# Transposed exponentials of a graph attention layer: moved by DMA and VectorE where TensorE turned them

**Profile.** One profiled execution on the slowest core, in us unless ns is written; L12 is line 12 of the kernel. 1 busy time (PEld: TensorE's weight loads), 2 busy tenths in 40 slices (PEclk: granted clock), 3 DMA queues, 4 the chain that ended last, 5 costly groups with the idle time before them and its releaser, 6 DMA issues.

```text
span 1283.7 us, 23174 instructions
## 1 busy us (share of the span) xinstructions
PE 1266.4 (99%) x7224; PEld 1097.1 (85%) x7224; DVE 696.6 (54%) x1384; ACT 481.2 (37%) x741; POOL 421.0 (33%) x958
## 2 busy tenths in 40 slices
PE   8999999999999999999999999999999999999997
PEld 8888888888888888888888888888888888888886
DVE  6756666555666954454445444544454445444544
ACT  6433333333334633433343334333433343334333
POOL 0377777777777201112111211111111111111111
PEclk9999999999999999999999999999999999999999
DMA  7676666666655763333333333333333333333320
GB/s 253 211 231 221 218 215 219 218 229 223 220 186 162 221 192 95 111 99 102 98 111 98 102 98 110 98 102 98 110 99 102 99 110 98 103 99 109 98 96 9
DMA packets 78985, 182.09 MB, mean 142 GB/s; under 512 B 8336, under 2 KB 37520, under 8 KB 78960
## 3 DMA queue, kind: packets, MB, share of 16 engines
q1 hardware_dynamic: 74400, 169.31, 41.8%
q0 software_dynamic: 4560, 12.46, 2.7%
HBM read 160.76 MB, written 20.97 MB: 142 GB/s over the span
## 4 chain that ended last, share of the span: by engine, by line
PE 96%; DVE 1%; ACT 1%; issue 1%; DMA 1%; SPq 0%; DVEq 0%; ACTq 0%
PE o_bank L426 19%; PE o_bank L535 18%; PE s_pair L366 10%; PE s_pair L368 10%; PE s_pair L367 10%; PE o_bank L428 9%; PE o_bank L537 9%; PE t_bank L522 9%; PE t_bank L452 0%; DMA adj_ring<-in_adj 0%; DVE z_stage L722 0%; ACT x1T_split L630 0%; DVE x1T_split L722 0%; PE t_bank L400 0%; DMA x_raw<-in_xT 0%
## 5 line engine op out<-in xcount | busy, mean ns | idle before, releaser
L535 PE MATMUL o_bank<-rhs_split,pT_split 128*128 128x512 f32 x1024 | 371.8, 403 | 0.0
L426 PE MATMUL o_bank<-rhs_split,a_split 128*128 128x512 f32 x1024 | 362.0, 399 | 0.0
L852 DVE CUSTOM_DVE_ANT_0 scores<-s_pair,adj_ring 128x1024 f32<-128x1024 f32 x128 | 156.7, 1224 | 358.5 <-PE s_pair L368 332.3
L679 ACT ACTIVATE pT_split<-t_bank 128x512 fp32r<-128x512 f32 x256 | 139.1, 596 | 501.3 <-PE t_bank L522 501.2
L428 PE MATMUL o_bank<-rhs_split,a_split 128*128 128x256 f32 x1024 | 287.5, 281 | 0.0
L537 PE MATMUL o_bank<-rhs_split,pT_split 128*128 128x256 f32 x1024 | 285.3, 279 | 0.0
L969 POOL TENSOR_TENSOR newton_a<-guess 128x1 f32<-128x1 f32 x63 | 38.3, 608 | 710.4 <-DVE guess L718 710.4
L426 PEld LDWEIGHTS o_bank<-rhs_split,a_split 128*128 128x128 f32 x1024 | 192.4, 188 | 47.8
L535 PEld LDWEIGHTS o_bank<-rhs_split,pT_split 128*128 128x128 f32 x1024 | 192.2, 188 | 38.1
L608 ACT ACTIVATE a_split<-a_raw 128x1024 fp32r<-128x1024 f32 x128 | 135.5, 1061 | 212.5 <-DMA a_raw<-in_adjT 152.1
L368 PE MATMUL s_pair<-x1T_split,z_tile 128*128 128x512 f32 x512 | 201.8, 394 | 0.0
(11 more groups left out here) (103 smaller groups left out, 1088.4 us busy)
## 6 DMA issues: line engine op xcount, KB each, us to landing
a_raw<-in_adjT SPq DMA_DIRECT2D x128, 512.0 KB, 5.9
adj_ring<-in_adj SPq DMA_DIRECT2D x128, 512.0 KB, 4.0
z_scratch<-z_stage SPq DMA_DIRECT2D x32, 256.0 KB, 3.2
z_tile<-z_scratch SPq DMA_DIRECT2D x32, 256.0 KB, 4.2
x_raw<-in_xT SPq DMA_DIRECT2D x8, 512.0 KB, 4.1
resid<-in_x SPq DMA_DIRECT2D x32, 128.0 KB, 2.3
x_scratch<-normed POOLq DMA_DIRECT2D x32, 128.0 KB, 2.2
x_bv_scratch<-x1b POOLq DMA_DIRECT2D x32, 128.0 KB, 2.8
```

The costliest lines, as they stand in the source:

```text
L426: pe.matmul(o_bank[slot][:, :], a_split[:, slot, c, HI, cols], rhs_split[:, jt, :, :], start=(jt == 0), stop=False)
L535: pe.matmul(o_bank[slot][:, :], pT_split[:, piece % 4, HI, k, :], rhs_split[:, jt, :, :], start=(jt == 0), stop=False)
L679: act.activation(pT_split[:, c % 4, HI].rearrange("p w n -> p (w n)"), t_bank[c % 2][:, :], ACT.Copy).then_inc(pT_hi, 1)
L852: dve.tensor_tensor_reduce(out=scores[:, slot, c * SCW:(c + 1) * SCW], in0=s_pair[c % 2].rearrange("p b n -> p (b n)"), in1=adj_ring[:, c ...
```

**Old kernel.**

| what | value |
|---|---|
| time, median of 3 runs | 1285.2 us (1278.24 to 1285.77) |
| the profiled execution | 1285.56 us, span 1283.7 us |
| busy, TensorE matmuls | 1266.4 us, 99% of the span |
| busy, VectorE | 696.6 us, 54% |
| busy, ScalarE | 481.2 us, 37% |
| busy, GpSimd | 421.0 us, 33% |
| moved by DMA | 182.09 MB, mean 142 GB/s |
| granted TensorE clock | 0.999 of full |

**Reference program.**

```python
agg = adj @ x
x   = layernorm(x + relu(agg @ W.T + b))        # layer 0

q, k, v = x @ Wq.T + bq, x @ Wk.T + bk, x @ Wv.T + bv
a   = q @ k.T / sqrt(256) + adj + adj           # 4096 x 4096
x   = layernorm(x + softmax(a, axis=-1) @ v)    # layer 1
```

**Patch.** The exponentials of a chunk go by DMA from `scores` to a new buffer `dealt`, both in SBUF: quarter a (of four) of the chunk's columns, from all 128 rows, lands on the 32 partitions from 32a. The four transfers are issued by SyncE in the order 0, 2, 1, 3; `dealt` holds two chunks. VectorE's 32x32 block transposition then writes the chunk into `pT` (one chunk). ScalarE makes the high parts from `pT`; the low part of the first half of a chunk is made by GpSimd, of the second half by VectorE. The rows of a tile and the nodes are reordered on the host and in access patterns so that the blocks fall right; row sums and a constant per row are brought into the new order by one small matmul each. TensorE's order is now: scores of chunk 0, `attend` of the tile behind for chunk 2, scores 1, `attend` behind 3, the sums, scores 2, `attend` 0, scores 3, `attend` 1.

SyncE, dealing (new), and its order in a step:

```diff
+            def deal(t, slot, c):
+
+                if not isinstance(t, int) or SC * t + c >= DR:
+                    hold(sp, "sync", pT_raw, SC * t + c + 1 - DR)
+                hold(sp, "sync", p_ready, SC * t + c + 1)
+                for a in (0, 2, 1, 3):
+                    sp.dma_start(dealt[a * S:(a + 1) * S, c % DR],
+                                 scores[:, slot, c * SCW + a * AW:c * SCW + (a + 1) * AW]).then_inc(p_dealt[c], 16)
+
             def feed(i, slot, again, ahead=2):
 
                 t = 2 * i + slot
+                deal(t, slot, 0)
...
+                deal(t, slot, 1)
                 if ahead >= 1:
-                    for c in range(AR, SC):
-                        sp.wait_ge(s_ready, SC * (t + 1) + c - AR + 1)
-                        load_adj(t + 1, c)
+                    sp.wait_ge(s_ready, SC * (t + 1) + 1)
+                    load_adj(t + 1, 2)
+                deal(t, slot, 2)
+                if ahead >= 1:
+                    sp.wait_ge(s_ready, SC * (t + 1) + 2)
+                    load_adj(t + 1, 3)
+                deal(t, slot, 3)
                 if ahead >= 2:
                     for c in range(AR):
-                        sp.wait_ge(s_ready, SC * (t + 2) + c - AR + 1)
+                        sp.wait_ge(s_ready, SC * (t + 1) + c + 3)
                         load_adj(t + 2, c)
```

TensorE:

```diff
                                             lambda part: z_tile[:, slot, part, h, :],
-                                            lambda part: x1T_split[:, h, part, c * SCW + b * BANK:
-                                                                   c * SCW + (b + 1) * BANK],
+                                            lambda part: x1T_split[:, h, part, :].rearrange(
+                                                "p (c w a j) -> p c a w j", c=SC, w=WC, a=QUADS, j=S
+                                            )[:, c, b * QUADS // 2:(b + 1) * QUADS // 2, :, :],
...
-            def turn(t, slot, c):
-
-                pe.wait_ge(p_ready, SC * t + c + 1)
-                for piece in range(PP * c, PP * (c + 1)):
-                    need(pe, pT_ready, HC * t + piece - 1)
-                    for k in range(GT):
-                        jt = piece * GT + k
-                        done = pe.transpose(t_bank[piece % 2][:, k * P:(k + 1) * P],
-                                            scores[:, slot, jt * P:(jt + 1) * P], ident[:, :])
-                    done.then_inc(p_turned, 1)
+            def move_sums(t, slot):
+
+                pe.wait_ge(p_ready, SC * (t + 1))
+                need(pe, sum_found, t - 1)
+                pe.matmul(t_bank[slot][:, 0:SC], to_tile[:, :], row_sum_of[:, slot, :],
+                          start=True, stop=True).then_inc(sum_moved, 1)
...
+                if not last:
+                    score(*ahead, 0)
...
+                    attend(*behind, 2)
+                if not last:
+                    score(*ahead, 1)
...
+                    attend(*behind, 3)
+                move_sums(t, slot)
+                if not last:
+                    score(*ahead, 2)
+                attend(i, slot, 0)
+                if not last:
+                    score(*ahead, 3)
+                attend(i, slot, 1)
```

ScalarE, order in a step:

```diff
-                for c in range(HC):
-                    pT_hi_part(t, c)
-                if not last:
-                    for c in range(SC):
-                        exp(t + 1, 1 - slot, c)
+                exp(t, slot, 0)
+                if not first:
+                    for c in range(HC - PP, HC):
+                        pT_hi_part(t - 1, c)
+                exp(t, slot, 1)
+                exp(t, slot, 2)
+                exp(t, slot, 3)
+                pT_hi_part(t, 0)
...
```

VectorE, and GpSimd's share of the low parts:

```diff
+            def transpose_p(t, c):
+
+                chunk_ready(dve, t if c else t - 1, (c - 1) % SC)
+                dve.wait_ge(p_dealt[c], 16 * QUADS * (t + 1))
+                dve.transpose(pT[:, :, :].rearrange("p w (q i) -> p q w i", q=QUADS),
+                              dealt[:, c % DR].rearrange("p q (w i) -> p q w i", i=S)
+                              ).then_inc(pT_raw, 1)
...
+                if not first:
+                    pT_lo(t - 1, 3)
+                if not last:
+                    add_adj(*ahead, 0)
...
+                transpose_p(t, 0)
+                pT_lo(t, 0)
+                if not last:
+                    add_adj(*ahead, 1)
+                transpose_p(t, 1)
+                if not first:
+                    residual(*behind)
+                    residual_stats(*behind)
+                pT_lo(t, 1)
+                if not last:
+                    add_adj(*ahead, 2)
+                transpose_p(t, 2)
+                pT_lo(t, 2)
+                if not last:
+                    add_adj(*ahead, 3)
+                    whole_max(t + 1, 1 - slot)
+                invert_sum(t, slot)
+                transpose_p(t, 3)
...
+            def pT_lo(t, c):
+
+                pool.wait_ge(pT_hi, HC * t + PP * c + 1)
+                pool.tensor_tensor(pT_split[:, PP * c % 4, LO], pT[:, 0:GT],
+                                   pT_split[:, PP * c % 4, HI].bitcast(F32), ALU.subtract).then_inc(pT_lo_pool, 1)
```

More of the change, by code:

```diff
@@ L44 @@
 HC = N // BANK
+S = 32
+QUADS = P // S
 AR = 2
+AW = SCW // QUADS
+WC = AW // S
 PP = HC // SC
+CT = TILES // SC
+DR = 2
 EPS = 1e-5
@@ L59, with two_layers @@
 AX_X = mybir.AxisListType.X
-def two_layers(nc, xT, x, adjT, adj, w0T, wq, wk, wvT, b0, bq, bk, bv, eye, out):
+def two_layers(nc, xT, x, adjT, adj, w0T, wq, wk, wvT, b0, bq, bk, bv, eye, to_tile_in,
+               to_score_in, out):
     z_dram = nc.dram_tensor("z_scratch", (TILES, P, 2, HALVES, P), F32, kind="Internal").ap()
@@ L81, in two_layers @@
     z_tile = at("z_tile", [P, 2, 2, HALVES, P], F32R, R_Z)
+    ident = at("ident", [P, P], F32, R_SPLIT)
+    to_score = at("to_score", [P, P], F32, R_SPLIT + KB // 2)
     u_all = at("u_all", [P, D], F32, R_SPLIT + KB)
@@ L91, in two_layers @@
     z_stage = at("z_stage", [P, 2, 2, HALVES, BANK], F32R, R_WORK + 8 * KB)
-    z_raw = at("z_raw", [P, HALVES, BANK], F32, R_WORK + 48 * KB)
+    z_raw = at("z_raw", [P, HALVES, BANK], F32, R_WORK + 24 * KB)
     b0_all = at("b0_all", [P, D], F32, R_WORK + 36 * KB)
@@ L97, in two_layers @@
     scores = at("scores", [P, 2, N], F32, R_WORK)
-    adj_ring = at("adj_ring", [P, AR, SCW], F32, R_WORK + 40 * KB)
+    dealt = at("dealt", [P, DR, QUADS, AW], F32, R_WORK + 32 * KB)
+    pT = at("pT", [P, CT, P], F32, R_WORK + 40 * KB)
+    adj_ring = at("adj_ring", [P, AR, SCW], F32, R_WORK + 44 * KB)
     small = [R_SMALL]
@@ L108, in little @@
         return t
-    ident = little("ident", [P, P])
+    to_tile = little("to_tile", [P, P])
     resid = little("resid", [P, 2, D])
@@ L153, in two_layers @@
         w0_ready = sem("w0_ready")
+        order_loaded = sem("order_loaded")
         m_product = sem("m_product")
@@ L183, in two_layers @@
         c_summed = sem("c_summed")
+        c_moved = sem("c_moved")
         c_ready = sem("c_ready")
@@ L192, in two_layers @@
         adj_loaded = [sem(f"adj_loaded{i}") for i in range(AR)]
+        p_dealt = [sem(f"p_dealt{i}") for i in range(SC)]
         x1b_loaded = [sem(f"x1b_loaded{i}") for i in range(2)]
@@ L199, in two_layers @@
         p_ready = sem("p_ready")
-        p_turned = sem("p_turned")
+        pT_raw = sem("pT_raw")
         pT_hi = sem("pT_hi")
-        pT_ready = sem("pT_ready")
+        pT_lo_pool = sem("pT_lo_pool")
+        pT_lo_dve = sem("pT_lo_dve")
         pv_done = sem("pv_done")
+        sum_moved = sem("sum_moved")
         sum_found = sem("sum_found")
@@ L218, in two_layers @@
         last_newton = sem("last_newton")
-        held = {name: sem(f"held_{name}") for name in ("sync", "vector", "gpsimd")}
+        held = {name: sem(f"held_{name}") for name in ("sync", "scalar", "vector", "gpsimd")}
         def hold(engine, name, semaphore, value):
@@ L230, in need, with chunk_ready @@
                 engine.wait_ge(semaphore, value)
+        def chunk_ready(engine, t, c):
+            need(engine, pT_lo_pool, SC * t + c + 1)
+            need(engine, pT_lo_dve, SC * t + c + 1)
         block = ctx.enter_context(nc.Block())
@@ L257, in _ @@
             sp.dma_start(bk_col[:, :], bk).then_inc(const_loaded, 16)
-            sp.dma_start(ident[:, :], eye).then_inc(const_loaded, 16)
+            sp.dma_start(to_tile[:, :], to_tile_in).then_inc(const_loaded, 16)
             for slot in range(2):
@@ L268, in _ @@
             load_a(1)
+            sp.wait_ge(y_product, 2 * GROUPS)
+            sp.dma_start(ident[:, :], eye).then_inc(order_loaded, 16)
+            sp.dma_start(to_score[:, :], to_score_in).then_inc(order_loaded, 16)
             with sp.Fori(1, TILES // 2) as i:
@@ L438, in _ @@
             aggregate(TILES - 1, 1, True, range(AC // 2))
+            pe.wait_ge(order_loaded, 32)
             pe.wait_ge(w_ready, 3)
@@ L530, in attend @@
                     need(pe, o_read, t - 1)
```

(122 more changed lines are left out.)

**Effect.** The kernel now needs 5.2% less time.

The changed kernel takes 1217.88 us (median of 4 runs, 1215.99 to 1218.7) where the kernel before took 1285.49 us in the same comparison: ratio 0.948, 95% interval 0.9448 to 0.9513. It is 67 us faster; 105 us were forecast. The profiled execution has a span of 1214.3 us against 1283.7 us.

The account below looks back on a forecast made before the run. TensorE was taken to bound the attention stage, at 22.2 us a step: 1285 us before, less 112 us for the transpositions, plus 7 us lost at the first and last tile, gave 1180 us, range 1166 to 1228 us.

Parts of the forecast that it names:

- 32 steps give back 112 us: Attention stage: without its transpositions TensorE needs 22.2 instead of 25.70 us a step, saving 3.5 us in each of 32 steps.
- VectorE 14.7 us, GpSimd up to 14 us, DMA 15 to 21 us: Attention step: forecast busy times of the engines taking over the work, against 22.2 us; DMA was called the tightest resource.
- I expect TensorE to go on setting the pace: Attention stage: TensorE stays the limit, at 22.2 us a step, with one tiny row-sum matmul added.
- The room in the order of work: Attention step: some 13 us from a chunk's exponentials to its first product, against about 9 us for dealing, turning and splitting.
- The work goes elsewhere, and must fit within 22.2 us: Attention step: the other engines' and DMA's added work has to fit the 22.2 us left for TensorE.
- Some 7 us lost again at the first and the last tile: First and last tile: no scores cover the longer path there, so some 7 us are added to the kernel.
- Quarters that land on only 32 partitions move so slowly that the queue needs 27 us a step: SyncE's queue, with adjacency loads: strongest way to a slower kernel, adding 32 x 1.3 us, about 1327 us; slower 0.13.

**Why the prediction was right in direction and 38 us too low.**

The main cause of the gain is that TensorE no longer transposes. In the kernel before it was busy for every microsecond of the 25.65 us step, and with its transpositions left out, and nothing put in their place, that kernel took 1186.5 instead of 1285.7 us, with a step of 22.37 us. The changed kernel's 1217.9 us is this gain of 99 us less 31 us that the new way costs. Point by point:

- **"32 steps give back 112 us."** Right in mechanism, mis-sized twice. I subtracted 3.5 us a step, four times the 0.87 us from the first start to the last end of eight transpositions; from their first start to the next product's start it is 0.79 us, and leaving them out gave 3.28 us a step (scores and products then take 5.595 us a chunk instead of the 5.55 us that a step of 22.2 us has). And I counted 32 steps, where the first two tiles and the tail gave back 1.4 us together. So it was 99 us in all, which is 13 of the 38 us.
- **"VectorE 14.7 us, GpSimd up to 14 us, DMA 15 to 21 us."** Measured in a step of 22.61 us: VectorE 16.0 us, GpSimd 9.7 us, DMA 0.87 x 22.61 = 19.7 us. GpSimd's low part took 1.30 us, not 2.4 us. The block transposition took 1.24 us where I assumed 1.22 us. VectorE's low part did not stay at 0.68 us: it takes 0.69 us when GpSimd makes no low part and 1.36 us when it overlaps with one, 1.03 us in the mean, and that is the 1.3 us by which VectorE's sum was short. Here the timeline of the changed kernel has both: GpSimd's begins at 785.72 us and takes 1.30 us, VectorE's begins at 786.20 us and takes 1.37 us, so that it ends 0.55 us after GpSimd's; later in the same step it overlaps only with the last 0.25 us of GpSimd's layernorm operation and takes 0.69 us. The Trainium skill, page "SBUF — State Buffer", section "SBUF: two separate sides", states that VectorE and GpSimd share a pair of ports under an exclusive lock, which an operation of VectorE with two inputs in SBUF also has to take against a GpSimd operation that reads SBUF. This trace agrees for the two low parts: VectorE's waits GpSimd's out, and GpSimd's takes no longer than its usual 1.30 us. The 0.25 us beside the layernorm operation cost nothing, which the rule alone would not give.
- **"I expect TensorE to go on setting the pace."** It did, but with nothing to spare, and at a step that I had put too low. From one row-sum matmul of TensorE to the next are 22.65 us, in 23 steps on end (22.65 to 22.69 us), against 22.37 us in the kernel that merely lacks the transpositions. The difference is TensorE's own work, which the sum had at nothing: with a contiguous score operand TensorE needs 22.56 us, so that 0.19 us are the row sums' matmuls (0.14 us) and the slower first scores behind them (2.83 instead of 2.78 us), and 0.09 us are the operand's runs of 32 elements.
- **The room in the order of work: from a chunk's exponentials to its first product some 13 us, against about 9 us for dealing, turning and splitting.** The cost was right, the room was not. For chunk 0 the path takes 9.5 us in the mean and the first product comes 10.9 us after the exponentials, as half of a step of 22.6 us is no more than 11.3 us. For chunk 3 the split is done 22.3 us after the exponentials and the product comes after 22.8 us: 0.6 us of room in the mean and 0.05 us in the tightest step.
- **"The work goes elsewhere, and must fit within 22.2 us."** I compared busy times with the step and found room. But the work forms a loop: row maximum, exponentials of chunk 0, dealing, and then VectorE's own row of four transpositions, low parts and adds up to the next row maximum, with a wait for ScalarE in three of the four chunks. The loop's open part is seen here in the changed kernel's timeline:

```profile
788.75 0.16 DVE L916 TENSOR_REDUCE chunk_max<-row_max_of 128x1 f32<-128x4 f32 x1
...
789.43 1.15 ACT L724 ACTIVATE scores<-scores,exp_bias 128x1024 f32<-128x1024 f32 x1 [3.26 <-DVE exp_bias L923]
...
790.77 2.51 SPq L362 DMA_DIRECT2D dealt<-scores  x4
...
796.19 1.25 DVE L929 STREAM_TRANSPOSE pT<-dealt 128x1024 f32<-128x1024 f32 x1 [2.19 <-DMA dealt<-scores]
```

  From the maximum to the transposition are 7.4 us, of which the exponentials are 1.3 us; 2.5 us go into issuing four transfers from one queue, 3 us more until they have landed, and VectorE, in its fixed order, stands idle for the last 2.19 us of them. In 400 us of steady steps (700 to 1100 us) the waits view of the changed kernel has for VectorE (waited for: us, times, longest):

```profile
DVE pT_split L778 <- ACT pT_split L730: 68.9, 53, 1.3
...
DVE pT L929 <- DMA dealt<-scores: 37.9, 18, 2.3
```

  and none for TensorE. Two kinds of runs show that this loop is as long as TensorE's work, to 0.2 us: with one operation of 0.43 us more on VectorE the kernel went from 1217.9 to 1233.8 us and the step from 22.61 to 23.25 us; and with a contiguous score operand, which lowers TensorE's need to 22.56 us, the step became 22.72 us and the kernel stayed at 1217.5 us, until half of the dealing was left out too: then the step was 22.56 us, as TensorE needs, and the time 1206.2 us. So once the steps of the changed kernel have settled the loop costs next to nothing by itself, but it would take away what a faster TensorE gave. Beside the 22.37 us a step of the kernel that merely lacks the transpositions, the changed kernel's 22.61 us (by VectorE's adds) cost 8 us, the last step counted in.
- **"Some 7 us lost again at the first and the last tile."** This is the term that was mis-sized most. Against the kernel that merely lacks the transpositions, the third tile is reached 7.9 us later and the tail is 13.5 us longer, 21 us. Two of the 7.9 us lie ahead of the stage, where the bias addition that now also permutes (z_raw) takes 1.19 instead of 0.69 us on ScalarE; the others lie in the second step, which takes 28.7 instead of 22.8 us. In the tail no scores cover the chain exponentials, dealing, transposition, split, so TensorE waits between chunks. I had also not read GpSimd's order. The timeline of the changed kernel at the start of the tail:

```profile
1176.03 1.22 POOL L1059 TENSOR_SCALAR normed<-acc,mean_var,rstd 128x256 f32<-128x256 f32 x1 [0.22 <-POOL rstd L1054]
...
1178.00 0.63 POOL L1108 DMA_DIRECT2D out<-normed  x1 [0.75 <-POOL normed L1059]
1178.66 1.28 POOL L1113 TENSOR_TENSOR pT_split<-pT,pT_split 128x512 fp32r<-128x512 f32 x1
1180.00 0.80 PE L572 MATMUL o_bank<-rhs_split,pT_split 128*128 128x512 f32 x1 [4.38 <-POOL pT_split L1113]
```

  TensorE is idle for 4.38 us for a low part that stands behind the layernorm of another tile. After this gap its granted clock is down to half, 1.2 instead of 2.4 GHz, for 3.4 us: a pair of products then takes 0.64 us instead of 0.35 us. With GpSimd's order changed in the last two tiles alone, the last store was issued 5.8 us earlier; that kernel took 1216.7 us all the same, held by GpSimd's closing drain. How the rest of the 13.5 us splits between the dealing's latency and the lowered clock was not measured by itself. Leaving out half of the dealing shortened the tail by 3 us. The windows view has three stretches of the tail at half the clock (length, then TensorE's busy time; the granted clock, 0.50 or 0.51, is the third figure from the end):

```profile
1180.00:1183.40 3.40, 3.40 (x11) 2.92 (x12) 1.25 (x1) 1.14 (x4) 0.15 (x1) 0.50 0.93 197
1190.20:1197.00 6.80, 5.81 (x18) 4.97 (x19) 4.83 (x8) 1.63 (x3) 3.12 (x9) 0.50 0.32 58
1203.90:1207.30 3.40, 3.40 (x12) 2.71 (x10) 0.00 (x0) 0.00 (x0) 0.00 (x0) 0.51 0.00 0
```

  After the first two TensorE waited again (0.52 and 3.23 us) for other engines' parts; the third, in the last product, is on the path to the end, and half of its 3.40 us, 1.7 us, is what the clock cost there, as an estimate.
- **"Quarters that land on only 32 partitions move so slowly that the queue needs 27 us a step."** This did not come. The list of DMA issues on the changed kernel's profile page has the quarters at 4.0 us to landing for 128 KB, and the queue kept up. The Trainium skill, page "SBUF — State Buffer", section "The DMA setup-cost knee", gives every transfer a fixed cost of some 2 us, mostly at completion; no run here separates that part from the rest of the 4.0 us.

The sum: 13 us for the worth of the transpositions, 31 us for the new way, less the 7 us that I had allowed for it, and half a microsecond in the time before (1285.5 instead of 1285 us) are the 38 us (rounded) between 1180 and 1218 us. Of the 31 us, the profiled executions place 8 in the steps, 8 ahead of the third tile and 13.5 in the tail. The measured time lies within the range of 1166 to 1228 us by the range's width, for the step and both ends were put too low and no error made up for another.

**What to carry to other kernels.**

When work is taken off the engine that sets the pace, do not stop at the other engines' busy times: write down the loop from one step's result through every in-order engine back to itself, waits included, and compare its length with the new step. Here an engine that was 71% busy had no time to give, and a single extra operation of 0.43 us in its order cost 16 us of kernel time. Then price what the change adds to the pacing engine itself, however small: 0.28 us a step here. Price a longer path at the ends of the loop as well, where nothing overlaps it: two thirds of what the new way cost (21 of 31 us) were lost at the start and in the tail.

**What was not expected of the hardware.**

- GpSimd's closing DRAIN takes 7.83 us in each of the eight traces, and begins when GpSimd is done with its work and its stores. It set the end of the kernel in one of them, where GpSimd's last store had been moved 3 us later, and was hidden in the other seven, where it ended 1.6 to 4.2 us ahead of the span's end. In these kernels GpSimd's last piece of work was therefore due some 8 us ahead of the end.
- The matmul whose moving operand of 512 columns comes in runs of 32 elements is slower by a little: in the kernel before, a chunk of 12 took 2.83 instead of 2.76 us with no other change, and the kernel 1298.8 instead of 1285.7 us. The products between such chunks changed as well (2.86 to 2.90 us there; 2.77 against 2.81 us in the changed kernel, the other way round), so that one kind of matmul can't be priced apart from its neighbours.
- In the tail of the changed kernel TensorE's granted clock fell from 2.4 to 1.2 GHz after idle gaps of 4.4, 2.9 and 3.2 us (0.79 of full speed in the mean over the tail). At the lower clock a pair of products took 0.64 us instead of 0.35 us.
- VectorE's low part, with both inputs in SBUF, took 1.36 us instead of 0.69 us when it began 0.48 us after GpSimd's low part of 1.30 us, and in all 39 such pairs from 700 to 1140 us it ended 0.55 us after that one.
